# Cross-attention and FFN on one core: on VectorE, a step's first maxima of the last group ahead of the shift's split

### What is the reference?

```python
# x (32, 56, 128), ctx (32, 1500, 128); _split_heads: (B, S, 128) -> (B, 16, S, 8)
k = _split_heads(ctx @ Wk + bk)
v = _split_heads(ctx @ Wv + bv)
q = _split_heads(_layernorm(x) @ Wq + bq)
scores = jnp.einsum('bhqd,bhkd->bhqk', q, k) / jnp.sqrt(jnp.float32(8))
attn = jax.nn.softmax(scores, axis=-1)
x = x + jnp.einsum('bhqk,bhkd->bhqd', attn, v).transpose(0, 2, 1, 3).reshape(B, S, 128) @ Wo + bo
# the gates choose expert 1 alone (its logit is 100, the others' 0)
x = x + relu(_layernorm(x) @ W1[1] + b1[1]) @ W2[1] + b2[1]
```

### What was edited?

In the last group of a step, VectorE takes the maxima of the group's first slot (slot 9) and then runs `split_shift`, where it ran `split_shift` first. Nothing else differs, on no other engine.

```diff
                 for group in range(GROUPS):
                     if group == GROUPS - 1:
                         before_maxima()
-                        if inside(b, 1):
-                            split_shift(b, b1_)
                     maxima(ST * group)
+                    if group == GROUPS - 1 and inside(b, 1):
+                        split_shift(b, b1_)
                     maxima(ST * group + 1)
```

### What does the profiler show before the change?

The page is one execution under the profiler, slowest core; times in us unless marked ns, Lnnn a source line. Parts: engine busy times, 40 slices in busy tenths (PEclk is TensorE's granted clock), DMA queues, the critical chain, the costliest instruction groups (busy, mean ns, idle before and its releaser), DMA issues.

```text
span 983.9 us, 31273 instructions
## 1 busy us (share of the span) xinstructions
PE 853.3 (87%) x11888; PEld 615.4 (63%) x11888; DVE 644.7 (66%) x1230; ACT 564.1 (57%) x1116; POOL 290.8 (30%) x408
## 2 busy tenths in 40 slices
PE   2798888988888898888888988888889888888987
PEld 1356666766666666666666666666666666666775
DVE  5476666676676766676667666666766766667644
ACT  1345656565565665655656655656665656556463
POOL 6442323232233232232322232323232333332000
PEclk9879999999999999999999999999999999999799
DMA  5333233333332333333223323232333333322001
GB/s 122 132 130 127 89 109 130 122 103 117 108 108 92 120 128 103 123 98 128 94 97 128 128 97 128 98 124 81 115 128 114 112 109 117 107 85 95 33 3 38
DMA packets 57967, 103.83 MB, mean 106 GB/s; under 512 B 9522, under 2 KB 53940, under 8 KB 57940
## 3 DMA queue, kind: packets, MB, share of 16 engines
q1 hardware_dynamic: 51492, 100.69, 30.2%
q0 software_dynamic: 6144, 2.76, 1.2%
q10 hardware_dynamic: 304, 0.00, 0.0%
HBM read 26.02 MB, written 0.92 MB: 27 GB/s over the span
## 4 chain that ended last, share of the span: by engine, by line
PE 75%; DVE 12%; ACT 6%; issue 5%; ACTq 1%; DMA 1%; DVEq 0%
PE ps L448 20%; PE ps L465 18%; PE ps L412 10%; PE ps L404 7%; DVE mx L810 7%; PE ps L426 7%; PE ps L396 6%; ACT probs L616 5%; DVE shift L825 2%; PE ps L479 1%; PE ps L473 1%; PE ps L437 1%; PE ps L433 1%; DMA bk_sb<-in_L_xattn_bk_dram 1%; PE ps L560 1%
## 5 line engine op out<-in xcount | busy, mean ns | idle before, releaser
L810 DVE TENSOR_REDUCE mx<-ps 112x1 f32<-112x500 f32 x768 | 481.5, 671 | 237.7 <-PE ps L426 229.4
L616 ACT ACTIVATE probs<-ps 125x448 f32<-125x448 f32 x768 | 375.1, 540 | 248.1 <-PE ps L448 246.3
L448 PEld LDWEIGHTS ps<-q_pack,k_pack 64*125 64x125 f32 x3072 | 197.6, 185 | 192.1 <-ACT probs L616 164.1
L448 PE MATMUL ps<-q_pack,k_pack 64*125 64x112 f32 x3072 | 248.9, 281 | 57.5 <-ACT probs L616 57.3
L336 POOL CAST k_hi<-k_full 128x500 fp32r<-128x500 f32 x96 | 57.6, 600 | 503.6 <-ACT k_full L642 503.6
L465 PE MATMUL ps<-probs,v_ext 125*32 125x112 f32 (+1 forms) x6144 | 183.4, 270 | 1.1 <-ACT probs L616 1.1
L426 PE MATMUL ps<-k_pack,q_diag 64*112 64x500 f32 x768 | 172.5, 442 | 2.5 <-DVE mx L810 1.9
L465 PEld LDWEIGHTS ps<-probs,v_ext 125*32 125x32 f32 (+1 forms) x6144 | 149.5, 108 | 14.6 <-ACT probs L616 6.0
L412 PE MATMUL ps<-wv_sb,ctx_t 128*125 128x128 f32 x768 | 110.3, 288 | 43.4 <-DVE mx L810 43.4
L412 PEld LDWEIGHTS ps<-wv_sb,ctx_t 128*125 128x125 f32 x768 | 94.3, 193 | 60.7 <-DVE mx L810 53.2
L338 POOL TENSOR_TENSOR k_lo<-k_full,k_hi 128x500 fp32r<-128x500 f32 x96 | 121.1, 1261 | 7.7
(11 more groups left out here) (81 smaller groups left out, 358.4 us busy)
## 6 DMA issues: line engine op xcount, KB each, us to landing
k_pack<-k_hi SPq DMA_DIRECT2D x192, 250.0 KB, 2.4
k_pack<-k_lo SPq DMA_DIRECT2D x96, 250.0 KB, 2.5
ctx_rows<-in_ctx_dram SPq DMA_DIRECT2D x32, 672.0 KB
ctx_rows<-in_ctx_dram SPq DMA_DIRECT2D x32, 78.0 KB
q_diag<-q_hi POOLq DMA_DIRECT2D x128, 14.0 KB, 1.6
q_diag<-q_lo POOLq DMA_DIRECT2D x64, 14.0 KB, 1.6
x_sb<-in_x_dram SPq DMA_DIRECT2D x1, 896.0 KB, 6.3
out_dram<-xn SPq DMA_DIRECT2D x3, 256.0 KB, 2.3
```

The lines of the kernel that those rows point to most:

```text
L448: last = mm(ps[0:KP, S_BANK[(2 * t + j) % 3], PC * g:PC * g + PC], k_pack[RT * j:RT * j + RT, b.par, g, KP * t:KP * t + KP], q_pack[RT * j ...
L616: nc.scalar.activation(probs[0:KP, 2 * (t % RING) + j], ps[0:KP, S_BANK[n % 3], 0:HALF], ACT.Exp, scale=SCALE).then_inc(exped, 1)
L810: vec.tensor_reduce(mx[:, bx.par, j, n % G, n // G:n // G + 1], ps[0:PC, bank, 0:UC], AX.X, ALU.max).then_inc(emptied[at % NP], 1)
```

### What were the times without the change?

| | before |
|---|---|
| median of 3 runs | 986.57 us (985.52 to 987.05) |
| profiled execution, its own time | 985.72 us |
| span of the profile | 983.9 us |
| TensorE busy (PE) | 853.3 us, 87% |
| VectorE busy (DVE) | 644.7 us, 66% |
| ScalarE busy (ACT) | 564.1 us, 57% |
| GpSimd busy (POOL) | 290.8 us, 30% |
| mean granted clock | 0.967 |

### What happened to the run time?

The kernel now needs 3.6% less time.

The kernel takes 949.96 us (median of 4 runs, 948.87 to 950.53) against 986.05 us before (4 runs): a ratio of 0.9635, 95% interval 0.9617 to 0.9654.

The account below looks back on a forecast made before the run. TensorE was taken to set the pace, with one wait before the last group's V projection on the path. 0.87 us less in some 30 steps gives 26 us: 986.57 − 26 = about 960.5 us, range 954 to 972.

Parts of the forecast that it names:

- Where the V projection's wait came from: Last group: V projection, idle 1.41 us, waits for slot 9's first maximum behind the split; maxima first start it at about 511.25.
- That casts are held by GpSimd: In the shift's split: VectorE's casts wait for GpSimd's instruction; last cast took 1.12 us, the shortest 0.186 us.
- the new split: VectorE's split behind the maxima: starts at 511.2 to 511.3, first cast held to 512.04, shift at about 512.9.
- The price of a step: L437 in the last group starts near 512.97 instead of 513.84: 0.87 us less in each of some 30 steps, 26 us.
- The loss that the prediction allowed for at the exponentials: Some of the gain may be lost again where exponentials set a wait; no size given.
- The step that failed: the clock: TensorE's granted clock: some gain may be lost if it falls with less idleness; no size in the sum.

### Why the mechanism was right and the size was not

**What happened.** The main cause of the 36 us is that TensorE's wait of 1.41 us per step, for a PSUM bank whose maximum VectorE had not taken, is gone; one of 0.39 us for the shift took its place. It paid twice. A regular step went from 27.84 to 26.93 us, and the steps of 29.4 us, every third or fourth one, went altogether. The 30 steps between the first and the thirty-first of 32 accumulator stores got 41.5 us shorter: 0.91 us in each is 27.4 us, the wait itself; 8 long steps at 1.58 us are 12.6 us; and the last of the 30 was 1.5 us shorter still, at a granted clock of 0.93 instead of 0.80. The start gave 5.8 us back.

**Where the V projection's wait came from.** The prediction said that the maxima of slot 9 stood behind the split, and that taking them first would free the bank before TensorE asks. So it was: with the change the V projection starts at once. As long as GpSimd's instructions hold the split up, both maxima have to come first: with only the first one ahead of the split, the wait came back at 1.19 us behind the V projection, in front of the next matmul (L433), and the kernel took 988.2 us. With GpSimd kept off the split, neither has to: the old order then took 928.8 us and the changed one 926.6 us.

**That casts are held by GpSimd.** The prediction read from a cast of 1.12 us, which ended 0.04 us behind GpSimd's subtraction, that GpSimd's instructions hold up VectorE's casts, and used it to put the new split at 1.6 to 1.7 us. It measured 1.75 us (470.85 to 472.60). It is now shown, not only read: when GpSimd waited for the split to end, in the old order, every cast took 0.18 to 0.19 us and the kernel 928.8 us. The Trainium skill, page "SBUF — State Buffer", section "Who interferes with whom", says that copies and casts of VectorE in a 2-port mode contend with GpSimd for a shared pair of SBUF ports, and that the one that comes second is blocked for the whole of the other's instruction; by that rule the casts end when GpSimd's instruction does, and the traces agree (491.48 behind 491.44), though none names the mode of a cast. The Trainium skill, same page and section, has a `tensor_tensor` of two SBUF inputs contend with GpSimd's reads as well, and the trace of the kernel with the split between the two maxima agrees: in three steps the split's first subtraction took 1.08 us instead of 0.17 and ended 0.03 us behind GpSimd's.

**The price of a step.** The prediction made a step 0.87 us shorter: one cast held until GpSimd's subtraction ends, two short ones behind it, and TensorE waiting a little for the last. The trace shows just that (casts of 0.69, 0.18 and 0.19 us, a wait of 0.39 us), and it measured 0.91 to 0.93 us. That term was right to 7%; with 30 steps it gave 26 us against 27.4. The loss that the prediction allowed for at the exponentials did not come: TensorE's waits for them are 57.3 us before and after.

**The step that failed: the clock.** The prediction put the clock at nothing in its sum and allowed for it only as a possible loss ("if the granted clock falls with less idleness"). It had the wrong sign in the steps, and is the 12.6 us of the long ones. Before, the granted clock was 0.94 in each long step. In one of them it was 0.55 from 457 to 460 us, mostly at the lower level of 1.2 GHz, just behind the idle time of 1.41 us that ended at 455.4 us, and attention's matmuls took 2.47 us there instead of 1.36. With matmuls of no use filling that gap in the old order, the regular steps still took 27.85 us but the long ones were gone, and the kernel took 976.4 us against 986.1. The mean of the whole profile, 0.967, had hidden this: in the loop it was not a steady level, but full speed with a drop every 85 to 113 us. Means over stretches of 140 us show only 0.97 to 0.99; cut by steps they show 27.84 and 29.41 us. The Trainium skill, page "TensorE: Matmul & The Clock Gate", section "What's actually happening", says that "the default state is throttled, and activity releases the throttle"; by that rule less idle time keeps the clock up, and the run with the gap filled agrees.

**What was not in the sum: the start and the last of the 30 steps.** In the first steps the changed kernel had 10 us at a clock of 0.50 (70 to 80 us) where the kernel before had 1.00, and stored its first accumulator 5.8 us later. Just ahead TensorE had idled 1.26 us for the shift. With the split between the maxima, and a wait of 1.63 us there, the clock was 0.50 again; it was 1.00 in the kernel before, with a wait of 0.92 us there, and in the changed order with GpSimd kept off the casts, with 0.40 us. That fits the same rule, but no run isolated it, and it stays open what share of the 5.8 us is the clock's. The 1.5 us more in the last of the 30 steps came with a higher clock as well, but not from the gap: with the gap filled in the old order that step ran at 0.71 instead of 0.80. Its cause stays open.

Without this start the kernel would have been near 944 us; without the long steps' part it would have been near 963, inside the range. The range of 954 to 972 had no room for the clock's gain.

### What carries over to other kernels?

Cut the trace into single steps of the loop before you price a wait: equal steps of unequal length, with the clock beside them, show what an idle time costs beyond itself. When a short instruction takes long, look for what ends just ahead of its end on another engine; keeping that neighbour away may be worth more than a new order (here 986 to 929 us, against 950 for the order). An engine that waits for two buffers one after the other gains only when both are free in time.

### What did the runs show of the hardware that was not expected?

An idle time of 1.41 us once in a step of 27.84 us, with 0.44 us of another wait shortly before it, was enough for TensorE's granted clock to drop, but only in one step of three or four, and so was one of 1.19 us in the kernel with the split between the maxima; with 0.19 us left of it (filled) or 0.39 us (the changed order) no regular step showed a drop. Matmuls whose result nobody read made the kernel 1.1% faster. A cast of 8 elements per partition that takes 0.19 us took up to 1.29 us beside GpSimd's subtraction of 1.25 us, and a subtraction that takes 0.17 us took 1.08 us; what they cost was set by the neighbour.
